# A state-space block on one core: decay factors loaded in 4 KB rows, two load streams on ScalarE's queue, a third weight buffer, masks built in the prologue

### What does this kernel compute?

```python
zxbcdt = xn @ in_proj_w.T                     # gate z, then x, B, C, then dt
xBC = silu(conv4(xBC) + conv_b)               # causal, 4 taps, one filter per channel
dt = softplus(dt + dt_bias); A = -exp(A_log)
# per head, with cs the running sum of A*dt:
#   y[i] = sum_{j<=i} exp(cs[i]-cs[j]) (C[i].B[j]) dt[j] x[j] + D x[i]
y = y * silu(z)
y = y * rsqrt(mean over the group of y*y + eps) * norm_w
out = x + y @ out_proj_w.T + ffn(xn)
```

### What was edited?

Five things are changed. The factors exp(cs) are computed once, in the prologue, stored in DRAM, and loaded for each cell as two transfers of 256 KB to the chip's memory, 4 KB for each partition, into two alternating buffers; `spread`, `exp_c` and the table `pick` are gone. These loads, the row of `segr` and the output weights are issued from ScalarE's queue in place of SyncE's. The weight tiles have three buffers in place of two. The masks in `segl` and `segr` are built by GpSimd at the end of its prologue instead of at the start of the scan. On TensorE `from_state` comes before the fourth tile of the cell and `segment_b` after it, and the tiles of B and C have changed places.

```diff
+AHEAD = 3
-         ("x", 9), ("x", 0), ("z", 2), ("x", 1),
+         ("x", 9), ("x", 1), ("z", 2), ("x", 0),
...
+        ecs_dram = nc.dram_tensor("ecs_scratch", [NT, G, 2, XT, P], F32, kind="Internal").ap()
-        wxs = sb(sets, "wxs", [P, 2, KT, P])
+        wxs = sb(sets, "wxs", [P, AHEAD, KT, P])
...
 # prologue, SyncE
+            sp.wait_ge(s_ecs, 1)
+            sp.dma_start(ecs_dram.rearrange("c g e t i -> (g e t) c i"), v[:]).then_inc(s_spill, 16)
...
 # prologue, GpSimd (then the sums are split as before, then the masks)
+            pool.wait_ge(s_csm, NT)
+            pool.wait_ge(s_cs, 3 * NT)
+            pool.tensor_copy(v[:].rearrange("p c (g e t) -> p (c g) e t", g=G, e=2),
+                             cs[:].rearrange("p c (g t e) -> p (c g) e t", g=G, e=2)).then_inc(s_perm, 1)
...
+            pool.memset(segl[:], 1.0).then_inc(s_mask, 1)
+            pool.memset(segr[:], 0.0).then_inc(s_mask, 1)
...
 # prologue, ScalarE
+            act.wait_ge(s_csm, NT + 3)
+            act.activation(v[:].rearrange("p t h -> p (t h)"), banks[0][:], ACT.Exp).then_inc(s_ecs, 1)
...
 # prologue, TensorE
+            pe.wait_ge(s_perm, 1)
+            for t in range(NT):
+                last = pe.transpose(banks[0][:, t * P:(t + 1) * P], v[:, t, :], ident[:])
+            last.then_inc(s_csm, 1)
             pe.wait_ge(s_csT, 2)
+            pe.wait_ge(s_ecs, 1)
...
 # scan, SyncE
-                    sp.wait_ge(w_lo, done(k - 1))
-                    sp.dma_start(wxs[:, k % 2], wp[g, k % TILES]).then_inc(d_w[k % 2], 16)
+                    sp.wait_ge(w_lo, done(k - AHEAD + 1))
+                    sp.dma_start(wxs[:, k % AHEAD], wp[g, k % TILES]).then_inc(d_w[k % AHEAD], 16)
...
 # scan, TensorE
-            def spread(q):
-                u, _, _, c = place(q)
-                pe.wait_ge(x_dt, done(q + 1))
-                pe.wait_ge(x_dec, done(q + 1))
-                for t in range(XT):
-                    last = pe.matmul(Z[:, t * P:(t + 1) * P], pick[:, t, :], segl[:, u % 2, c], start=True, stop=True)
-                last.then_inc(ec_mm, 1)
...
                 if more:
                     segment_a(q + 1)
-                    spread(q + 1)
                 for k in ks[2:3]:
                     project(k)
                 if more:
-                    segment_b(q + 1)
+                    from_state(q + 1)
                 for k in ks[3:4]:
                     project(k)
                 if more:
-                    from_state(q + 1)
+                    segment_b(q + 1)
                     gram(q + 1)
                 project_out(q)
...
 # scan, ScalarE (load_row and load_out are those of SyncE, with act for sp)
+            def load_ecs(q):
+                if q < CELLS and not fresh(q):
+                    _, half, g, c = place(q)
+                    act.wait_ge(u1_d, done(q - 1))
+                    for e in range(2):
+                        act.dma_start(ecs[e * HD:(e + 1) * HD, q % 2].rearrange("p t i -> p (t i)"),
+                                      bc(ecs_dram[half * CH + c, g, e].rearrange("t i -> (t i)"), 0, [HD, XT * P])
+                                      ).then_inc(d_ecs[q % 2], 16)
-            def exp_c(q):
-                act.wait_ge(ec_mm, done(q + 1))
-                act.wait_ge(u1_d, done(q))
-                act.activation(ecs[:], Z[:], ACT.Exp).then_inc(e_c, 1)
...
             for q in range(CELLS):
...
+                if fill:
+                    load_out(q // CH)
+                load_ecs(q + 2)
...
                 if more:
                     exp_a(q + 1)
-                    exp_c(q + 1)
                 square(q)
                 if more:
                     exp_b(q + 1)
+                load_row(q + 2)
...
 # scan, VectorE, decay_off
-                dve.wait_ge(e_c, done(q + 1))
+                dve.wait_ge(d_ecs[q % 2], 32 * spreads(q))
                 dve.wait_ge(y_d, done(q))
-                dve.tensor_tensor(ya[:].rearrange("p t i -> p (t i)"), Z[:], ecs[:], ALU.mult).then_inc(u1_d, 1)
+                dve.tensor_tensor(ya[:].rearrange("p t i -> p (t i)"), Z[:],
+                                  ecs[:, q % 2].rearrange("p t i -> p (t i)"), ALU.mult).then_inc(u1_d, 1)
```

More of the change, by code:

```diff
@@ L97, in build @@
         dch = sb(sets, "dch", [P, G, XT])
-        d_w = [sem(f"d_w{b}") for b in range(2)]
+        segl = sb(sets, "segl", [ROWS, 2, CH, P], BF16)
+        segr = sb(sets, "segr", [ROWS, HG, P], BF16)
+        d_w = [sem(f"d_w{b}") for b in range(AHEAD)]
         d_const = sem("d_const")
@@ L102, in build @@
         prologue(nc, sb, sem, banks, xnp, acc, ident, upper, epsc, hidden, wdt, dt_bias, a_log, c1, c2, w1, w2,
-                 cs_dram, tab_dram, rest_dram, wp, wxs, d_w, cw, cb, norm_w, d_skip, cws, cbs, nws, dch, d_const)
-        scan(nc, sb, sem, banks, wxs, d_w, xnp, acc, ident, upper, epsc, wp, wout, cws, cbs, nws, dch, d_const,
-             cs_dram, tab_dram, rest_dram, state_dram, out)
+                 cs_dram, ecs_dram, tab_dram, rest_dram, wp, wxs, segl, segr, d_w, cw, cb, norm_w, d_skip, cws, cbs, nws, dch, d_const)
+        scan(nc, sb, sem, banks, wxs, segl, segr, d_w, xnp, acc, ident, upper, epsc, wp, wout, cws, cbs, nws, dch, d_const,
+             cs_dram, ecs_dram, tab_dram, rest_dram, state_dram, out)
 def prologue(nc, sb, sem, banks, xnp, acc, ident, upper, epsc, hidden, wdt, dt_bias, a_log, c1, c2, w1, w2,
-             cs_dram, tab_dram, rest_dram, wp, wxs, d_w, cw, cb, norm_w, d_skip, cws, cbs, nws, dch, d_const):
+             cs_dram, ecs_dram, tab_dram, rest_dram, wp, wxs, segl, segr, d_w, cw, cb, norm_w, d_skip, cws, cbs, nws, dch, d_const):
     TT = G * HG
@@ L137, in prologue @@
         tot = sb(ctx, "tot", [P, NT, NH])
-        csT = sb(ctx, "csT", [P, NT, P])
         tabs = sb(ctx, "tabs", [P, G, TABS, CH, HG])
@@ L172, in prologue @@
         s_seg = sem("p_seg")
+        s_ecs = sem("p_ecs")
+        s_perm = sem("p_perm")
+        s_mask = sem("p_mask")
+        s_stage = sem("p_stage")
         s_split = sem("p_split")
         high = banks[2]
+        csT = xn[:].rearrange("p b (t c) -> p (b t) c", c=P)
         def residual(t):
@@ L196, in _ @@
                 sp.dma_start(w2s[:, part], w2[:, part]).then_inc(s_w[name], 16)
-            for t in range(2):
+            for t in range(AHEAD):
                 sp.dma_start(wxs[:, t], wp[0, t]).then_inc(d_w[t], 16)
@@ L213, in _ @@
                              tabs[:].rearrange("p g a c h -> p g (a c h)")).then_inc(s_spill, 16)
-                sp.wait_ge(s_spill, 16 * (1 + (half + 1)))
+                sp.wait_ge(s_spill, 16 * (2 + (half + 1)))
             sp.wait_ge(s_add, NT)
             sp.dma_start(rest_dram, rest[:].rearrange("p c n -> p (c n)")).then_inc(s_spill, 16)
-            sp.wait_ge(s_spill, 16 * (2 + HALVES))
+            sp.wait_ge(s_spill, 16 * (3 + HALVES))
         @block.gpsimd
@@ L237, in _ @@
                                    ALU.subtract).then_inc(s_split, 1)
+            pool.wait_ge(s_csm, NT)
+            pool.wait_ge(s_cs, 3 * NT)
+            pool.tensor_copy(v[:].rearrange("p c (g e t) -> p (c g) e t", g=G, e=2),
+                             cs[:].rearrange("p c (g t e) -> p (c g) e t", g=G, e=2)).then_inc(s_perm, 1)
             pool.wait_ge(s_csT, 2)
-            flat = csT[:].rearrange("p t c -> p (t c)")
+            flat = csT.rearrange("p t c -> p (t c)")
             for m in range(PARTS):
@@ L247, in _ @@
                     pool.tensor_tensor(flat, flat, csb[:, m], ALU.subtract).then_inc(s_seg, 1)
+            pool.memset(segl[:], 1.0).then_inc(s_mask, 1)
+            pool.memset(segr[:], 0.0).then_inc(s_mask, 1)
+            pool.wait_ge(s_mask, 2)
+            pool.affine_select(out=segl[:], in_=segl[:], compare_op=ALU.is_ge, fill=0.0, base=0,
+                               pattern=[[0, 2], [0, CH], [1, P]], channel_multiplier=-2).then_inc(s_mask, 1)
+            pool.affine_select(out=segr[:], in_=segr[:], compare_op=ALU.is_ge, fill=FAR, base=0,
+                               pattern=[[0, HG], [1, P]], channel_multiplier=-2).then_inc(s_mask, 1)
+            pool.wait_ge(s_mask, 4)
+            pool.affine_select(out=segl[:], in_=segl[:], compare_op=ALU.is_ge, fill=0.0, base=1,
+                               pattern=[[0, 2], [0, CH], [-1, P]], channel_multiplier=2).then_inc(s_stage, 1)
+            pool.wait_ge(s_stage, 1)
+            pool.memset(segr[PAIRS:], 0.0).then_inc(s_stage, 1)
+            pool.wait_ge(s_stage, 2)
+            pool.memset(segl[PAIRS:], 1.0).then_inc(s_mask, 1)
+            pool.wait_ge(s_mask, 5)
+            for m in range(PARTS):
+                pool.affine_select(out=segr[:], in_=segr[:], compare_op=ALU.not_equal, fill=-1.0, base=-PAIRS - m * HG,
+                                   pattern=[[-1, HG], [0, P]], channel_multiplier=1).then_inc(s_stage, 1)
+                pool.wait_ge(s_stage, m + 3)
         @block.scalar
@@ L285, in tables @@
                 if half:
```

(82 more changed lines are left out.)

### Where does the old version spend its time?

How to read it: one execution, slowest core, us unless ns; L and a number is a source line. 1 busy time by engine, 2 the same in 40 slices (tenths; PEclk the granted TensorE clock), 3 DMA queues, 4 the chain that set the end, 5 groups by cost and what they waited for, 6 DMA issues and landing times.

```text
span 2203.1 us, 26984 instructions
## 1 busy us (share of the span) xinstructions
PE 2061.4 (94%) x10056; PEld 1383.9 (63%) x10056; DVE 1593.6 (72%) x2303; ACT 964.0 (44%) x1290; POOL 465.2 (21%) x385
## 2 busy tenths in 40 slices
PE   6799957999999999999999999999999999999987
PEld 4344425676767676766676666666666666666654
DVE  6443423586868686868687868798887879797965
ACT  2100003655555545454545445454544545455531
POOL 1100023222222222222222222222121222222200
PEclk9799988999999999999999999999999999999998
DMA  5000003213131312121212231211212121212110
GB/s 196 29 15 0 1 19 100 59 35 104 35 104 35 99 40 94 44 94 45 87 46 91 57 114 48 81 57 59 75 59 80 54 80 54 85 54 80 54 44 20
DMA packets 67361, 139.14 MB, mean 63 GB/s; under 512 B 11280, under 2 KB 16528, under 8 KB 66720
## 3 DMA queue, kind: packets, MB, share of 16 engines
q1 hardware_dynamic: 67232, 137.42, 19.4%
HBM read 127.69 MB, written 9.70 MB: 62 GB/s over the span
## 4 chain that ended last, share of the span: by engine, by line
PE 66%; issue 6%; DVE 6%; ACT 5%; DMA 2%; POOL 1%; SPq 0%; POOLq 0%; ACTq 0%; DVEq 0%
PE bank L710 31%; PE bank L809 18%; PE bank L726 4%; PE bank L739 3%; PE bank L761 3%; DVE conv L1046 2%; PE bank L768 2%; ACT wos L926 2%; PE bank L751 2%; DVE conv L1050 2%; DMA wxs<-wp 2%; ACT L906 1%; ACT conv L877 1%; PE bank L792 1%; ACT M L906 1%
## 5 line engine op out<-in xcount | busy, mean ns | idle before, releaser
L710 PE MATMUL bank<-xnp,wxp 128*128 128x512 f32 x3456 | 883.7, 408 | 43.5 <-POOLq L1018 30.0
L710 PEld LDWEIGHTS bank<-xnp,wxp 128*128 128x128 f32 x3456 | 650.8, 192 | 199.5 <-POOLq L1018 30.9
L981 POOL TENSOR_TENSOR wxp<-wxs,wxp 128x512 fp32r<-128x512 f32 x288 | 392.4, 1367 | 1097.8 <-ACT wxp L870 1097.7
L809 PE MATMUL bank<-wos,gT 128*128 128x512 f32 x1024 | 453.2, 596 | 2.6 <-DVE gT L1126 2.6
L1046 DVE SCALAR_TENSOR_TENSOR conv<-bank,cws,conv 128x509 f32<-128x509 f32 (+2 forms) x480 | 357.9, 746 | 31.1 <-ACT conv L877 19.8
L809 PEld LDWEIGHTS bank<-wos,gT 128*128 128x128 f32 x1024 | 191.0, 192 | 218.9 <-issue 215.9
L877 ACT ACTIVATE conv<-bank,cbs,cws 128x512 f32<-128x512 f32 x160 | 123.9, 775 | 310.3 <-PE bank L710 310.3
L870 ACT ACTIVATE wxp<-wxs 128x512 fp32r<-128x512 f32 x288 | 179.2, 622 | 62.4 <-DMA wxs<-wp 44.9
L1153 DVE SCALAR_TENSOR_TENSOR M<-M,gb 128x1024 f32<-128x1024 f32 x128 | 176.4, 1378 | 7.5 <-DVE gb L1145 0.5
L901 ACT ACTIVATE xT<-conv 128x512 f32<-128x512 f32 x160 | 100.1, 625 | 186.4 <-DVE conv L1050 110.2
L885 ACT ACTIVATE gT<-bank 128x512 f32<-128x512 f32 x128 | 76.3, 596 | 224.2 <-PE bank L710 223.5
(11 more groups left out here) (133 smaller groups left out, 2128.1 us busy)
## 6 DMA issues: line engine op xcount, KB each, us to landing
wxs<-wp SPq DMA_DIRECT2D x288, 256.0 KB, 2.7
wos<-wout SPq DMA_DIRECT2D x64, 512.0 KB, 5.3
state_scratch<-S SPq DMA_DIRECT2D x8, 512.0 KB, 2.9
S<-state_scratch SPq DMA_DIRECT2D x8, 512.0 KB, 3.6
w1s<-w SPq DMA_DIRECT2D x1, 3584.0 KB, 14.3
w2s<-w SPq DMA_DIRECT2D x2, 1792.0 KB, 20.7
out<-acc SPq DMA_DIRECT2D x8, 256.0 KB, 3.2
tab_scratch<-tabs SPq DMA_DIRECT2D x2, 768.0 KB, 4.8
```

The costliest lines, as they stand in the source:

```text
L710: last = pe.matmul(bank(k), wxp[:, k % 2, a, kk, :], xnp[:, half, b, kk, :], start=kk == 0 and a + b == 0, stop=kk == KT - 1 and a == 1)
L809: last = pe.matmul(Y[:, 512:512 + HID], gT[u % 2][:, t, tokens(q)], wos[:, t, :], start=t == 0, stop=t == XT - 1)
L981: pool.tensor_tensor(wxp[:, k % 2, 1], wxs[:, k % 2], wxp[:, k % 2, 0], ALU.subtract).then_inc(w_lo, 1)
```

### What were the times without the change?

| | |
|---|---|
| time, median of 3 runs | 2201.09 us (2200.22 to 2203.66) |
| profiled execution | 2204.8 us, its span 2203.1 us |
| granted TensorE clock, mean | 0.973 of full speed |
| TensorE matmuls | busy 2061.4 us (94%) |
| VectorE | busy 1593.6 us (72%) |
| ScalarE | busy 964.0 us (44%) |
| GpSimd | busy 465.2 us (21%) |
| DMA | 139.14 MB, mean 63 GB/s |

### What was expected?

The prediction took TensorE to bound the loop, its time being its queued work plus few waits: 2201 - 27 - 4 - 27 - 22 - 3 + 5 + 3 = 2126 us, between 2103 and 2150 us.

### Faster or slower?

The kernel now needs 4.5% less time.

The changed kernel takes 2099.53 us (2097.02 to 2104.7, 4 runs) against 2200.65 us for the kernel before: a ratio of 0.9545, with an interval of 0.952 to 0.9571. The profiled execution took 2098.56 us, its span 2096.5 us.

What follows compares the result with a forecast made beforehand.

Steps and rivals of the forecast that it cites:

- the segment matmuls' waits: In the loop, segment matmuls wait 37.9 us for the exponential of M; 22 us expected back, the rest staying in cells without projections.
- its second reason: In the loop, ScalarE no longer has the third exponential between the two of M; part of the 22 us expected back.
- The prologue's cost of 5 us: In the prologue, TensorE waits for a permuting copy, eight transposes and an exponential: 5 us added.
- 27 for the masks: At the scan's start, moving GpSimd's masks hides TensorE's 30.0 us wait, less about 3 us for first weight tiles: 27 us.
- 4 for the third tile: The third weight buffer removes about 4 us of TensorE's 7.3 us of waits for a weight tile.
- the eight matmuls: In the loop, the eight spread matmuls leave TensorE's queue: 0.42 us a cell, 27 us over 64 cells.
- The loads on ScalarE's queue: In each cell, issues cost nothing, loads 3 us; rival: ScalarE held up, about 1.5 us a cell, 2219 us; slower: chance 0.05.
- VectorE was expected to give 3 us: In the loop, VectorE's 128.9 us of waits shrink as the state product comes a projection earlier; TensorE gains only 3 us.

### Why was the prediction right in direction and too small?

**What made the kernel 101 us faster.** The largest part is TensorE's order in a cell: the state product and a projection now stand between the two pairs of segment matmuls. With that order alone put back in the changed kernel, it took 2159.18 us, 57 us more (ratio to the kernel before 0.9804 against 0.9545). Next come eight matmuls a cell that are gone (29 us when eight of that shape were put back), the masks moved into the prologue (15 us when put back, without the table that is no longer needed; 31 us of the profiled start with all that came along), and the third weight buffer (8 us, hardly more than the noise). These are prices with the rest in place, each known to about 7 or 8 us; they add to 109 us, and that uncertainty allows for the difference to 101. The move of loads to ScalarE's queue and the third exponential's absence were not tried by themselves.

**Where it was wrong: the segment matmuls' waits were mis-sized.** The prediction read 37.9 us of waits for the exponential of M in the whole run, expected 22 us back and left the rest to the cells without projections. It had not asked where the waits lie. Between 400 and 2114 us of the kernel before there are 32.0 us of them, in the first cell of almost every unit, 2.3 us or so each; only 2.4 us lie in the last four cells and 3.5 us ahead of the first cell. The waits of the kernel before for it, from 400 to 1200 us and from 1200 to 2114 us (total us, times, longest):

```profile
PE bank L768 <- ACT M L906: 13.5, 6, 2.4
PE bank L768 <- ACT M L906: 18.5, 8, 2.5
```

All 32.0 us went. The new order took them away, as the prediction had it; its second reason, the third exponential gone from ScalarE, did not: without that exponential but with the old order the waits were 45.6 us. They came from ScalarE's scaling of the output weights ahead of that exponential: with the old order kept but four of the eight scalings put behind the exponential, the waits in this stretch fell to 3.2 us and the kernel took 2113.84 us, 46 us less than with the old order alone. The term for these waits and what goes with them was thus 22 us, where the runs showed 32 us of waits and 9 us of clock in the first cells.

**What it left out: the clock behind a wait.** The prediction had no term for TensorE's clock. In the kernel before, 14 units have such a wait in their first cell; in 6 of these cells the mean granted clock was 0.94, in the others 1.00. Among units 1 to 5 the slow ones took 30.6 to 30.7 us and the others 29.2. In the changed kernel the mean was 1.00 over the whole stretch from 395 to 2028 us, and with the old order it was 0.94 again in the first cell of unit 2. Six times 1.5 us is about 9 us. In the last four cells it rose from 0.84 to 0.91; 0.84 of 78.3 us is 65.8 us, and 0.91 of 68.5 us is 62.3 us, so some 6 of the 9.8 us gained there may be clock. That is an estimate on the high side, since not all of the time there goes with TensorE's clock: 12.2 us of waits for VectorE stand in it in both kernels. The page "TensorE: Matmul & The Clock Gate" of the Trainium skill says, in Part 1: The HAM clock gate, that the throttled state is the default and that activity releases it. The trace agrees in direction: the projection right behind the wait of 2.43 us took 4.28 us, where the same twelve matmuls take 3.06 us. Behind 8 of the 14 waits the clock did not fall.

**The prologue's cost of 5 us was too high.** For the new copy, transposes and exponential, TensorE waited 0.6 us for the permuted sums and 1.4 us for their exponential. GpSimd's first instruction of the scan came at 313.8 us, as before (314.0 us). In four other kernels with the same prologue it came at 315.6 to 317.0 us, and with the old prologue in another kernel at 313.8 us, so 2 to 3 us is the fairer price; this is an estimate from single profiles.

**Right in the sum, in part by luck.** For the start of the scan 31 us were forecast, 27 for the masks and 4 for the third tile, and 31.3 us went. But the wait ahead of the first projection fell from 30.0 to 8.2 us, by 21.8 and not by 27: the first weight tile is behind 8.2 us of it, where 3 us were allowed. Another wait of 4.6 us for a weight tile is gone, and most of the rest went with the clock, which the prediction did not count: behind the first wait its mean was 0.96 in the kernel before (345 to 426 us) and 1.00 in the changed one (320 to 394.5 us). For the eight matmuls 27 us were forecast, 0.42 us in each of 64 cells, from the time between the first of them and the projection behind them. Put back, such eight cost 0.51 us, in fewer cells, 27.4 us in the cells with projections; so the price of one was low by a fifth.

**What was right.** The loads on ScalarE's queue did no harm that a wait shows. A weight tile lands after 2.8 us in the median (2.7 before) and a piece of the output weights after 5.7 us (5.3). The page "DMA: Bandwidth & Descriptors" of the Trainium skill says, in Issuing engines are not separate DMA queues, that transfers started by several engines run on the same 16 DMA engines and that only the issue time is saved; these times agree with it, since the loads moved to another queue land no sooner. VectorE, which uses the factors, shows no wait for their loads, and its waits for the state product fell from 128.9 to 6.3 us. Its scaling of the state product in the changed kernel (busy us, mean ns, idle before):

```profile
L1106 DVE TENSOR_TENSOR ya<-bank,ecs 128x1024 f32<-128x1024 f32 x56 | 68.3, 1219 | 7.3 <-PE bank L749 6.3
```

**A smaller miss on the other side.** VectorE was expected to give 3 us by being earlier. Instead TensorE, faster by itself, caught up with it in the second half, and its waits for the convolution there rose from 3.9 us to 12.9 us.

**The sum with measured terms**, from 2201 us: 31 for the start, 27 for the eight matmuls, 32 for the segment waits between the first cell and the last four, 9 for the clock in the first cells, 3 for a wait for a weight tile where the two halves of the tokens meet, 10 for the last four cells, against 9 for the convolution. That is 2098 us, 1.5 us below the measured 2099.5 us. So close a fit is partly chance: the terms are read from the profiled runs, which differ by 106.6 us, and the medians differ by 101 us.

**Could the order have been had without the rest?** No. In the kernel before, the new order alone took 2261.37 us, 59 us more than without it (ratio 1.0266). There the factors go through the same bank as the state product and through ScalarE's third exponential, and TensorE waited 67.9 us for that instead of for M. Loading the factors is thus what lets the state product fill the gap, and worth more than its eight matmuls. That is read from the waits; what the loading and the order give together, without the masks and the third buffer, was not tried.

### What carries over to other kernels?

Ask where a sum of waits lies before a share of it is taken: the waits by stretch showed that 32 of 37.9 us stood in one cell of four, behind a job of another engine that comes once per unit. A wait on TensorE is worth more than its length where the clock falls behind it: here that was 6 of 14 waits of 2.3 us or so, at 1.5 us each. Where one engine is late by a fixed few us, work that depends on neither result can be put in the gap, but only after its own inputs have been taken off the late engine; the order tried alone can be a loss.

### What did the runs show that was not expected?

- The same kind of wait, about 2.4 us long, was followed by the lower clock in 6 of 14 first cells and not in the others; what decides it was not tried.
- One reordering of TensorE's program changed the time by -57 us in one kernel and by +59 us in the other, where two tiles changed places with it.
- Moving four ScalarE instructions, 2.55 us together (all eight in the last unit), behind one exponential was worth 46 us over 15 units, 3 us a unit.
- ScalarE waited 65.4 us for weight tiles with two buffers, and the kernel was only 8 us slower for it.
- The eight matmuls put back cost 0.51 us a cell although TensorE waits 13.2 us for VectorE elsewhere; none of them went into those waits.
